# GpSimd's order in a decoder layer: rotations ahead of the first norm's roots, the context split behind the second rotation

## The chip, the core and the metric

The kernel runs on one core of a Trainium2 chip. The time is that of the device in microseconds (us) for one execution of the whole program; the median over several runs is compared. The core has five engines that run side by side, each through its own list of instructions, in order: TensorE (PE in the profile; its weight loads are PEld), VectorE (DVE), ScalarE (ACT), GpSimd (POOL) and SyncE (SP, which here issues the transfers). They meet only at semaphores. SBUF is the on-chip memory of 128 partitions, PSUM the memory that TensorE writes, in 8 banks.

## The reference

A decoder layer over 64 sequences of 128 tokens, width 256, in float32:

```
x = layernorm(x + self_attention(x))        # 16 heads of 16, rotary positions on q and k, causal
x = layernorm(x + cross_attention(x, ctx))  # both directions, mixed by a gate:
                                            #   g*char2sub + (1-g)*sub2char, g = sigmoid([c2s,s2c] Wg + bg)
x = layernorm(x + experts(x))               # RMS norm, router logits, each of 16 experts takes its
                                            #   512 best tokens, gelu MLP 256-1024-256, gated sum
```

`_layernorm(x) = (x - mean) / sqrt(var + 1e-5)`. The change lies in the part that does the first two lines and the router.

## The kernel before

`decoder_attention` (from line 72 on) works through 32 groups of G = 2 sequences ("batches" j = 0 and 1 of a group). It is a software pipeline written out by hand: every engine has a `body(i)`, one pass, and in pass i the stages of five groups stand side by side. Projection, rotation and split of group i+1, self-attention of group i, the first norm and the cross-attention's products of group i-1, cross-attention, gate and second norm of group i-2, router of group i-3. A pass has 8 units s = 0 to 7 (4 units of 4 heads for each batch), and `body` says in which unit an operation stands. Passes -2 to 3 are written out, 4 to 29 are a hardware loop, 30 to 34 are written out again. Nothing reorders the lists; what an engine waits for are the `need(engine, semaphore, count)` lines at the head of each helper.

Products in float32 are made from a high and a low part. Each operand is therefore split: a rounded copy, then the difference. On GpSimd `split_x` (lines 439, 441) does it for the inputs and `split_context` (450, 452) for the context `cT_raw`, which the load queue brings once per pass (`cT_loaded`); it is issued in SyncE's list behind the two loads of `xT_raw`, of which the second waits for `xT_ready`, GpSimd's split of the batch before.

The other work of GpSimd in a pass:

- `rope_products_of` and `rope_sums` (lines 462, 463, 474, 475) rotate queries and keys of group i+1, one batch at a time, from `qkb`, VectorE's evacuation of the projection (line 1143, unit 0 for batch 0 and unit 4 for batch 1). TensorE transposes the result (`roped`, line 610) in units 2 and 5.
- `norm1_root` (504, 506) makes 1/sqrt(var + eps) of group i-1 from VectorE's `mv1` (line 1211, units 0 and 3); VectorE's `norm1` (1221) then makes `x1`, which TensorE transposes at line 698 in unit 5.
- `gate_ends` (485, 486) makes the gate's difference and the sum base of group i-2, which `gate_and_stats` on VectorE (1296, 1299, 1301) reads in units 5 and 6.
- `keep_x1` (495), `norm2_roots` (517 to 527), `add_bias` (535).

Line 278 is a one-element operation that stands as a spacer ahead of some of them. TensorE's `features(i - 1, 1)` in unit 5 needs `cT_ready`, the split context.

Other lines that are spoken of: 1342 and 1343, four small writes of the router's probabilities in VectorE's unit 4, ahead of `v_out` (1151, the values of the self-attention) and of `norm1(i - 1, 1)`; on ScalarE 1078, the evacuation of the transposed router logits, which waits for `v_out`, and behind it 1046, the high part of the transposed mixture of batch 1; then 980 and 983, the transposed `x1`; VectorE's low part of `x1T` (1227) follows it. Line 795 is the transpose of the cross-attention's probabilities, line 804 their product with the values, line 641 the transpose of the self-attention's probabilities, line 838 the transpose of the router's normed rows, line 568 the helper of all split products.

The rest of the program (choice of tokens, experts, last norm) comes after all passes and is the same in both kernels.

Of the kernel before, what the change touches and what calls it, by code (L numbers as in the profile page):

```python
# [68 lines left out]
def decoder_attention(nc, d, qk_dram, x2_dram, rows_dram, logits_dram, probs):  # L69

    with ExitStack() as ctx:
# [338 lines left out]
        def _(pool):  # L411
# [31 lines left out]
            def split_context(g):  # L443

                if not exists(g):
                    return
                need(pool, cT_loaded, 16 * (g + 1))
                need(pool, xv_done, 2 * G * g)
                hold_pool(pool)
                pool.tensor_copy(cT[:, 0], cT_raw[:]).then_inc(cT_high, 1)  # L450
                pool.wait_ge(cT_high, g + 1)
                pool.tensor_tensor(cT[:, 1], cT_raw[:], cT[:, 0].bitcast(F32), ALU.subtract).then_inc(cT_ready, 1)
# [12 lines left out]
            def rope_sums(g, j):  # L465

                if not exists(g):
                    return
                n = G * g + j

                need(pool, qkT_done, n - 1)
                need(pool, rope_products, 2 * n + 2)
                r = roped[:, j].rearrange("p (h two k) -> p h two k", two=2, k=HD // 2)
                pool.tensor_tensor(r[:, :, 0], by_cos[:, :, 0], by_sin[:, :, 1], ALU.subtract)
                pool.tensor_tensor(r[:, :, 1], by_sin[:, :, 0], by_cos[:, :, 1], ALU.add).then_inc(rope_ready, 1)

            def gate_ends(g, j):

                if not exists(g):
                    return  # L480
                n = G * g + j
                need(pool, var2_ready, n - 1)
                need(pool, mixed_ready, n + 1)
                need(pool, kept, g + 1)
                pool.tensor_tensor(diff[:, j], mixed[:, j, 0], mixed[:, j, 1], ALU.subtract)
                pool.tensor_tensor(base[:, j], x1_kept[:, j], mixed[:, j, 1], ALU.add).then_inc(base_ready, 1)
# [10 lines left out]
            def norm1_root(g, j):  # L497

                if not exists(g):
                    return  # L500
                n = G * g + j
                need(pool, x1_ready, n - 1)
                need(pool, var1_ready, n + 1)
                pool.tensor_tensor(rstd1[:, j], mv1[:, j, 1:2], eps_col[:], ALU.add).then_inc(pool1, 1)  # L504
                need(pool, pool1, n + 1)
                pool.tensor_tensor(rstd1[:, j], rstd1[:, j], minus_half[:], ALU.pow).then_inc(rstd1_ready, 1)
# [30 lines left out]
            def body(i):  # L537
                if isinstance(i, int) and i == -1:
                    pool.wait_ge(first_loaded, 16 * len(FIRST_LOADS))
                if isinstance(i, int) and i == 0:  # L540
                    pool.wait_ge(later_loaded, 16 * len(LATER_LOADS))
                norm1_root(i - 1, 0)
                rope_products_of(i + 1, 0)
                rope_sums(i + 1, 0)
                split_x(i + 1, 1)
                split_context(i - 1)
                gate_ends(i - 2, 0)
                norm1_root(i - 1, 1)
                rope_products_of(i + 1, 1)
                rope_sums(i + 1, 1)  # L550
                gate_ends(i - 2, 1)
                split_x(i + 2, 0)
                keep_x1(i - 1)
                norm2_roots(i - 2)
                add_bias(i)
# [574 lines left out]
        def _(dve):  # L1130
# [82 lines left out]
            def norm1(g, j):  # L1213
                if not exists(g):
                    return
                n = G * g + j

                need(dve, kept, g)
                need(dve, x1T_done, g)
                need(dve, rstd1_ready, n + 1)  # L1220
                dve.tensor_scalar(x1[:, j], pre1[:, j], mv1[:, j, 0:1], rstd1[:, j], ALU.subtract, ALU.mult).then_inc(x1_ready, 1)
# [123 lines left out]
            def body(i):  # L1345
                for s in range(G * UNITS):
                    if s == 0:
                        qk_out(i + 1, 0)
                        values_out(i - 2, 0, 0)
                    if s == 2:  # L1350
                        v_out(i, 1)
                        for j in range(G):
                            router_maximum(i - 3, j)
                    if s == 3:
                        qkT_low(i + 1, 0)
                    if s == 4:
                        qk_out(i + 1, 1)
                        mixedT_low(i - 2, 0)
                    if s == 6:
                        qkT_low(i + 1, 1)  # L1360
                    if s % 2 == 0:
                        probs_out(*unit(i, s))
                    maxima(*unit(i, s + 2))
                    if s == 0:
                        values_out(i - 2, 1, 0)
                        norm1_stats(i - 1, 0)
                        cross_maxima(i - 2, 0)
                    if s == 1:
                        normalise_heads(i - 1, 1)
                        cross_maxima(i - 2, 1)  # L1370
                        norm1(i - 1, 0)
                    if s == 2:
                        cross_reciprocal(i - 2, 0)
                        heads_low(i - 1, 1)
                    if s == 3:
                        norm1_stats(i - 1, 1)
                        cross_reciprocal(i - 2, 1)
                    if s == 4:
                        for j in range(G):
                            router_probs(i - 3, j)  # L1380
                        v_out(i + 1, 0)
                        norm1(i - 1, 1)
                        gate_out(i - 2, 0)
                    if s == 5:
                        normalise_heads(i, 0)
                        mixedT_low(i - 2, 1)
                        x1T_low(i - 1)
                        gate_and_stats(i - 2, 0)
                        gate_out(i - 2, 1)
                    if s == 6:  # L1390
                        heads_low(i, 0)
                        values_out(i - 1, 0, 1)
                        gate_and_stats(i - 2, 1)
                    if s == 7:
                        values_out(i - 1, 1, 1)
                        for j in range(G):
                            norm2(i - 2, j)
                        for j in range(G):
                            rms_norm(i - 2, j)
                    if isinstance(i, int) and i == 0:  # L1400
                        fold_low(s)
                        low_parts(range(s - 1, s) if s in (3, 4, 5) else ())
# [826 lines left out]
```

## Time and profile before

| what | value |
|---|---|
| median of 3 runs | 1819.66 us (1816.43 to 1822.83) |
| the profiled execution | 1816.95 us, its span 1814.9 us |
| TensorE busy | 1554.8 us, 86% of the span |
| VectorE busy | 1416.1 us, 78% |
| ScalarE busy | 956.0 us, 53% |
| GpSimd busy | 1072.0 us, 59% |
| TensorE in the 40 slices | 5899999999999999999999999634469989999950 |
| GpSimd in the 40 slices | 4556656756666665675666663300078888888733 |

The attention passes fill the first 26 slices, some 1165 us. Each digit of a slice is an engine's busy share in tenths. There TensorE stands at 9 and GpSimd at 5 to 7. The times of the rows below are from one execution, and a start of 595.48 is counted from the start of the span.

### The profile page before, as it was taken

How to read it: one execution, taken by the hardware profiler on the slowest of the kernel's cores; microseconds unless marked ns; L12 is line 12 of the kernel's file. 1: busy time of each engine (PE TensorE's matmuls, PEld its weight loads, DVE VectorE, ACT ScalarE, POOL GpSimd, SP SyncE). 2: the span in 40 equal slices, each digit the busy share in tenths (PEclk: the TensorE clock that was granted, in tenths of full speed). 3: DMA queues.
4: the chain of work that ended last, by engine and by line, in shares of the span. 5: the costliest groups of instructions: out<-in, count | busy, mean ns of one | idle time of the engine just before them, and what ended most of it. 6: DMA issues, size and time to landing. Idle time of an engine off the chain costs nothing. (4 is left out here: it accounts for less than half of the span.)

```text
span 1814.9 us, 42582 instructions
## 1 busy us (share of the span) xinstructions
PE 1554.8 (86%) x12826; PEld 1390.8 (77%) x12826; DVE 1416.1 (78%) x3454; ACT 956.0 (53%) x2609; POOL 1072.0 (59%) x1467
## 2 busy tenths in 40 slices
PE   5899999999999999999999999634469989999950
PEld 4888988888888888888888888533458878778840
DVE  4578888888888888888888887568758777877835
ACT  2567666666665766666666666300334434433417
POOL 4556656756666665675666663300078888888733
PEclk8899999999999999999999999978779999999975
DMA  5334443443433334343343342010045444454428
GB/s 183 115 103 114 118 120 108 117 120 95 129 114 104 119 117 113 108 117 123 95 131 112 100 119 73 31 31 0 7 158 136 124 133 120 115 139 112 111 45 349
DMA packets 152994, 203.22 MB, mean 112 GB/s; under 512 B 27937, under 2 KB 130209, under 8 KB 147185
## 3 DMA queue, kind: packets, MB, share of 16 engines
q1 hardware_dynamic: 136880, 176.88, 31.3%
q0 software_dynamic: 14336, 17.35, 5.6%
q10 hardware_dynamic: 1728, 8.39, 1.1%
q8 instruction: 24, 0.39, 0.1%
q14 instruction: 26, 0.21, 0.0%
HBM read 134.28 MB, written 68.26 MB: 112 GB/s over the span
## 5 line engine op out<-in xcount | busy, mean ns | idle before, releaser
L937 ACT ACTIVATE probs_a<-bank,nmax 128x128 f32<-128x128 f32 x1024 | 297.7, 400 | 14.4 <-DVE nmax L1167 11.5
L1932 PE MATMUL cbank<-xeT,w 128*128 128x512 f32 x768 | 194.7, 411 | 33.4 <-ACT h_full L1986 27.9
L1986 ACT ACTIVATE h_full<-cbank,b 128x512 f32<-128x512 f32 x128 | 88.0, 688 | 236.3 <-PE cbank L1932 176.7
L1932 PEld LDWEIGHTS cbank<-xeT,w 128*128 128x128 f32 x768 | 148.6, 197 | 74.6 <-ACT h_full L1986 34.5
L1949 PE MATMUL cbank<-w,h 128*128 128x256 f32 x1536 | 183.0, 279 | 0.6 <-DVE h L2030 0.6
L1949 PEld LDWEIGHTS cbank<-w,h 128*128 128x128 f32 x1536 | 179.8, 188 | 1.9 <-DVE h L2030 1.0
L1167 DVE TENSOR_REDUCE nmax<-bank 128x4 f32<-128x512 f32 x256 | 174.6, 682 | 7.3 <-PE bank L626 5.8
L641 PE MATMUL bank<-ident,probs_a 128*128 128x128 f32 x1024 | 154.5, 274 | 0.8 <-ACT probs_T L947 0.7
L626 PE MATMUL bank<-kstack,qstack 128*128 128x256 f32 x512 | 151.2, 377 | 0.0
L641 PEld LDWEIGHTS bank<-ident,probs_a 128*128 128x128 f32 x1024 | 123.0, 142 | 13.6 <-ACT probs_T L947 1.2
L1884 POOL DMA_INDIRECT x_rows<-y,scatter_rows x64 | 106.7, 1667 | 18.2 <-issue 18.2
L2028 DVE CAST h<-h_full 128x512 fp32r<-128x512 f32 x128 | 88.9, 694 | 36.3 <-ACT h_full L1986 35.8
L568 PE MATMUL bank<-wqk,xT 128*128 128x512 f32 x384 | 106.0, 413 | 12.0 <-DVE wv L1135 9.8
L278 POOL TENSOR_TENSOR pool_pad<-eps_col 1x1 f32<-1x1 f32 x128 | 29.5, 231 | 133.8 <-DMA cT_raw<-in_cT 133.4
L626 PEld LDWEIGHTS bank<-kstack,qstack 128*128 128x128 f32 x512 | 98.2, 192 | 9.7
L568 PE MATMUL bank<-wg,mixedT 128*128 128x256 f32 x768 | 103.7, 283 | 2.3 <-DVE mixedT L1279 2.3
L568 PEld LDWEIGHTS bank<-wg,mixedT 128*128 128x128 f32 x768 | 95.7, 188 | 3.6 <-DVE mixedT L1279 3.1
L622 PE MATMUL bank<-mask,ident_bf 128*128 128x512 bf16 x256 | 97.8, 382 | 0.4 <-DMA kstack<-qk_halves 0.3
L462 POOL TENSOR_TENSOR by_cos<-qkb,rope_cos 128x512 f32<-128x512 f32 x64 | 81.5, 1274 | 25.6 <-DVE qkb L1143 25.6
L504 POOL TENSOR_TENSOR rstd<-mv,eps_col 128x1 f32<-128x1 f32 x64 | 12.2, 191 | 137.8 <-DVE mv L1211 137.8
L2030 DVE TENSOR_TENSOR h<-h_full,h 128x512 fp32r<-128x512 f32 x128 | 88.9, 694 | 4.4
L1176 DVE COPY probs_T<-bank 128x512 f32<-128x512 f32 x128 | 87.0, 680 | 5.2 <-PE bank L641 5.2
(258 smaller groups left out, 4431.4 us busy)
## 6 DMA issues: line engine op xcount, KB each, us to landing
qk_halves<-qkT SPq DMA_DIRECT2D x64, 512.0 KB, 2.8
w_raw<-in_w SPq DMA_DIRECT2D x32, 1024.0 KB
qstack<-qk_halves SPq DMA_DIRECT2D x192, 128.0 KB, 2.9
kstack<-qk_halves SPq DMA_DIRECT2D x384, 64.0 KB, 2.9
normed_rows<-row SPq DMA_DIRECT2D x64, 136.0 KB, 1.9
xT_raw<-in_xT SPq DMA_DIRECT2D x64, 128.0 KB, 2.4
xb<-in_x SPq DMA_DIRECT2D x32, 256.0 KB, 2.7
cT_raw<-in_cT SPq DMA_DIRECT2D x32, 256.0 KB, 3.3
```

The lines of the kernel that those rows point to most:

```text
L568: last = pe.matmul(out, stationary(a, c), moving(b, c), start=(k == 0 and c == 0), stop=(k == len(PASSES) - 1 and c == chunks - 1))
L622: pe.matmul(bank[t % 2][:], ident_bf[:], mask[:].rearrange("p h k -> p (h k)"), start=True, stop=False)
L626: last = pe.matmul(bank[t % 2][:, k * 2 * T:(k + 1) * 2 * T], qstack[:, j, tile, :], kstack[:, j, :, tile, :], start=False, stop=(k == 1))
L641: last = pe.transpose(bank[2][:, h * T:(h + 1) * T], probs_a[:, t, h], ident[:])
L937: last = act.activation(probs_a[:, t, h], bank[t % 2][:, h * T:(h + 1) * T], ACT.Exp, bias=nmax[:, UNITS * j + t, h:h + 1])
L1167: dve.tensor_reduce(out=nmax[:, UNITS * j + t], in_=bank[t % 2][:].rearrange("p (h k) -> p h k", h=HU), axis=AX_X, op=ALU.max, negate=True ...
L1884: pool.indirect_dma_start(sum_all, bass.IndirectOffsetOnAxis(ap=scatter_rows[:, k, q:q + 1], axis=0), y[:, k, q], None, compute_op=ALU.add ...
L1932: last = pe.matmul(bank[m % 2][:], w1[:, k, a, c, m * P:(m + 1) * P], xeT[:, b, c, :], start=(s == 0 and c == 0), stop=(s == 2 and c == DC ...
L1949: last = pe.matmul(bank[5 + q % 2][:, 0:D], h[:, k, a, m, q * P:(q + 1) * P], w2[:, k, b, m, :], start=(s == 0 and m == 0), stop=(s == 2 a ...
L1986: act.activation(h_full[:, m % 2], bank[m % 2][:], ACT.Gelu, bias=b1[:, k, m:m + 1]).then_inc(gelu_ready, 1)
L2028: dve.tensor_copy(h[:, k, 0, m], h_full[:, m % 2]).then_inc(h_high, 1)
L2030: dve.tensor_tensor(h[:, k, 1, m], h_full[:, m % 2], h[:, k, 0, m].bitcast(F32), ALU.subtract).then_inc(h_ready, 1)
```

## The change

GpSimd's list of a pass is put in another order: the rotation and the input split of the first batch now come before the root of the first batch; the root of the second batch follows at once; the context split and the first batch's gate ends stand behind the second rotation. On VectorE the norm of the first batch moves from unit 1 to unit 3, ahead of the statistics of the second batch. No instruction is added or removed, and TensorE, ScalarE and SyncE keep their lists.

```diff
                     pool.wait_ge(later_loaded, 16 * len(LATER_LOADS))
-                norm1_root(i - 1, 0)
                 rope_products_of(i + 1, 0)
                 rope_sums(i + 1, 0)
                 split_x(i + 1, 1)
-                split_context(i - 1)
-                gate_ends(i - 2, 0)
+                norm1_root(i - 1, 0)
                 norm1_root(i - 1, 1)
                 rope_products_of(i + 1, 1)
                 rope_sums(i + 1, 1)
+                split_context(i - 1)
+                gate_ends(i - 2, 0)
                 gate_ends(i - 2, 1)
...
                     if s == 1:
                         normalise_heads(i - 1, 1)
                         cross_maxima(i - 2, 1)
-                        norm1(i - 1, 0)
                     if s == 2:
                         cross_reciprocal(i - 2, 0)
                         heads_low(i - 1, 1)
                     if s == 3:
+                        norm1(i - 1, 0)
                         norm1_stats(i - 1, 1)
                         cross_reciprocal(i - 2, 1)
```

GpSimd's list in pass 2 of the kernel before, from the first root to the context split (x and xT are the inputs, cT the context, rstd the root, roped the rotated tile):

```order
L504 TENSOR_TENSOR rstd<-mv,eps_col 128x1
L506 TENSOR_TENSOR rstd<-rstd,minus_half 128x1
L462 TENSOR_TENSOR by_cos<-qkb,rope_cos 128x512
L463 TENSOR_TENSOR by_sin<-qkb,rope_sin 128x512
L474 TENSOR_TENSOR roped<-by_cos,by_sin 128x32x8
L475 TENSOR_TENSOR roped<-by_sin,by_cos 128x32x8
L278 TENSOR_TENSOR pool_pad<-eps_col 1x1
L439 CAST xT<-xT_raw 128x2x128
L441 TENSOR_TENSOR xT<-xT_raw,xT 128x2x128
L278 TENSOR_TENSOR pool_pad<-eps_col 1x1
L450 CAST cT<-cT_raw 128x512
L452 TENSOR_TENSOR cT<-cT_raw,cT 128x512
```

The first root stood ahead of the rotation, and the context split ahead of everything that belongs to the second batch.

The same engine and pass with the change, from the end of the first rotation's input split to the context split:

```order
L441 TENSOR_TENSOR xT<-xT_raw,xT 128x2x128
L504 TENSOR_TENSOR rstd<-mv,eps_col 128x1
L506 TENSOR_TENSOR rstd<-rstd,minus_half 128x1
L504 TENSOR_TENSOR rstd<-mv,eps_col 128x1
L506 TENSOR_TENSOR rstd<-rstd,minus_half 128x1
L462 TENSOR_TENSOR by_cos<-qkb,rope_cos 128x512
L463 TENSOR_TENSOR by_sin<-qkb,rope_sin 128x512
L474 TENSOR_TENSOR roped<-by_cos,by_sin 128x32x8
L475 TENSOR_TENSOR roped<-by_sin,by_cos 128x32x8
L278 TENSOR_TENSOR pool_pad<-eps_col 1x1
L450 CAST cT<-cT_raw 128x512
L452 TENSOR_TENSOR cT<-cT_raw,cT 128x512
```

Both roots now stand together, and four rotation instructions lie between them and the context split.

VectorE's list in a full pass with the change, from the maxima of unit 3 to the evacuation of the second batch's queries and keys:

```order
L1167 TENSOR_REDUCE nmax<-bank 128x4
L1221 TENSOR_SCALAR x<-pre,mv,rstd 128x256
L1205 TENSOR_TENSOR pre<-bank,xb 128x256
L1207 BN_STATS stats<-pre 128x6
L274 MEMSET dve_pad 1x1
L1211 BN_AGGR mv<-stats 128x2
L1273 RECIPROCAL xrec<-xsum 128x2
L1143 TENSOR_TENSOR qkb<-bank,bqkv 128x512
```

In the kernel before, L1221 stood 12 rows further up, directly ahead of `v_out`'s L1151 of unit 2; here it is ahead of the second batch's statistics.

## Rows read from the trace of the kernel before

**Rows 1.** Busy us of each engine (count), TensorE clock, DMA share, GB/s, loop stretch.
```profile
core 0: us, PE busy (x) PEld busy (x) DVE busy (x) ACT busy (x) POOL busy (x), PEclk, DMA share, GB/s
175.00:1045.00 870.00, 846.96 (x7557) 768.05 (x7556) 752.62 (x1876) 574.31 (x1827) 543.01 (x875) 1.00 0.38 114
```

**Rows 2.** The context tile, load queue: ns min/median/max, first and last start us.
```profile
L390 SPq MOVE cT_raw<-in_cT x26: 29/29/29, 174.7 to 1044.2; - x26
```

**Rows 3.** Waits from 200 to 1150 us: total us, times, longest.
```profile
POOL pool_pad L278 <- DMA cT_raw<-in_cT: 116.8, 27, 4.6
...
PE bank L838 <- DVE qkb L1143: 13.4, 25, 0.6
PE bank L610 <- POOL roped L475: 10.3, 26, 0.5
```

**Rows 4.** Timeline of TensorE, one pass: start us, us, operation, [idle before, releaser].
```profile
588.98 0.44 PE L795 MATMUL bank<-ident,xprobs 128*128 128x128 f32 x2
...
590.04 0.63 PE L610 MATMUL bank<-ident,roped 128*128 128x128 f32 x4 [0.40 <-POOL roped L475]
...
591.37 0.60 PE L641 MATMUL bank<-ident,probs_a 128*128 128x128 f32 x4
...
602.08 1.66 PE L568 MATMUL bank<-cT,wx 128*128 128x256 f32 x12
```

**Rows 5.** Timeline of TensorE in a pass that has no rotations.
```profile
1109.94 0.44 PE L795 MATMUL bank<-ident,xprobs 128*128 128x128 f32 x2
...
1110.91 1.13 PE L804 MATMUL bank<-shared,xprobs_T 128*128 128x256 f32 x4 [0.32 <-ACT xprobs_T L1024]
1112.04 0.63 PE L641 MATMUL bank<-ident,probs_a 128*128 128x128 f32 x4
```

**Rows 6.** Timeline of GpSimd, the pass of rows 4.
```profile
585.10 0.19 POOL L504 TENSOR_TENSOR rstd<-mv,eps_col 128x1 f32<-128x1 f32 x1 [3.94 <-DVE mv L1211]
...
585.90 1.28 POOL L462 TENSOR_TENSOR by_cos<-qkb,rope_cos 128x512 f32<-128x512 f32 x1
...
595.48 0.18 POOL L278 TENSOR_TENSOR pool_pad<-eps_col 1x1 f32<-1x1 f32 x1 [4.31 <-DMA cT_raw<-in_cT]
...
596.29 1.28 POOL L452 TENSOR_TENSOR cT<-cT_raw,cT 128x512 fp32r<-128x512 f32 x1
...
599.71 1.27 POOL L462 TENSOR_TENSOR by_cos<-qkb,rope_cos 128x512 f32<-128x512 f32 x1
...
603.04 0.74 POOL L475 TENSOR_TENSOR roped<-by_sin,by_cos 128x256 f32<-128x256 f32 x1
```

**Rows 7.** Timeline of VectorE, the same pass.
```profile
594.64 0.18 DVE L1211 BATCH_NORM_AGGREGATE mv<-stats 128x2 f32<-128x6 f32 x1
...
595.27 0.69 DVE L1143 TENSOR_TENSOR qkb<-bank,bqkv 128x512 f32<-128x512 f32 x1 [0.37 <-PE bank L568]
...
599.38 0.43 DVE L1151 TENSOR_TENSOR v_aug<-bank,bqkv 128x256 f32<-128x256 f32 x1
599.87 1.26 DVE L1221 TENSOR_SCALAR x<-pre,mv,rstd 128x256 f32<-128x256 f32 x1
...
604.25 0.77 DVE L1227 TENSOR_TENSOR x1T<-x1T_raw,x1T 128x512 fp32r<-128x512 f32 x1 [0.86 <-ACT x1T L983]
...
606.60 0.43 DVE L1301 BATCH_NORM_STATS2 stats<-pre 128x6 f32<-128x256 f32 x1
```

**Rows 8.** Two lines of VectorE, 200 to 1150 us: ns min/median/max.
```profile
L1221 DVE TENSOR_SCALAR x<-pre,mv,rstd x56: 402/656/1267, 205.2 to 1144.7; 128x256 f32<-128x256 f32 x56
...
L1343 DVE TENSOR_SCALAR probs<-lexp,lrec x56: 221/232/789, 215.5 to 1144.3; 128x16 f32 x50, 128x16 f32<-128x16 f32 x6
```

**Rows 9.** Timeline of ScalarE, the pass of rows 4.
```profile
599.92 0.37 ACT L1078 ACTIVATE lgT<-bank 16x256 f32<-16x256 f32 x1 [1.21 <-DVE v_aug L1151]
600.65 0.60 ACT L1046 ACTIVATE mixedT<-bank 128x512 fp32r<-128x512 f32 x1 [0.36 <-PE bank L814]
```

**Rows 10.** Timeline of VectorE in the next pass without rotations.
```profile
1147.90 0.69 DVE L1227 TENSOR_TENSOR x1T<-x1T_raw,x1T 128x512 fp32r<-128x512 f32 x1 [0.76 <-ACT x1T L983]
...
1149.50 0.43 DVE L1301 BATCH_NORM_STATS2 stats<-pre 128x6 f32<-128x256 f32 x1
```

## The prediction

> **What bounds the kernel now.** I read the page first, then the busy times of the stretch in which the loop over the sequences repeats, then the waits of that stretch, and last the timelines of the four engines over one pass. In the repeating stretch TensorE is busy 846.96 of 870 us and its clock is granted in full [rows 1]. The address move ahead of the context load stands once in each of the 26 passes that are a loop, from 174.7 to 1044.2 us, so a pass takes 869.5 / 25 = 34.78 us [rows 2]. The time outside these passes (token choice, experts, last norm) is not touched.
>
> In the waits the largest numbers belong to GpSimd: 27 times, 116.8 us in all, it sat 4.3 us in front of the context split until the context had landed [rows 3]. That engine is not the bound; what counts is TensorE's idle time. There are two gaps per pass: 13.4 us over 25 times for the bank that VectorE's query/key evacuation frees (behind the router norm), and 10.3 us over 26 times for the rotated queries and keys of the first sequence [rows 3]. So 0.4 to 0.6 us per pass hangs on the rotation that the change makes earlier, and as much on VectorE's chain at the end of the pass.
>
> **The two sides of the move on GpSimd.** All times below are those of one pass of the before trace. Today the first root starts at 585.10 and the rotation behind it at 585.90, a root being 0.80 us [rows 6]; the rotated tile is there about 4.0 us later (a rotation lasts from 599.71 to 603.04 + 0.74, thus 4.07 [rows 6]), and TensorE starts its transposes at 590.04 after 0.40 us of idle time [rows 4]. With the change the rotation waits only for the evacuated queries and keys, which are ready near 582.1, and ends near 586.1. This wait disappears. What TensorE meets next is ScalarE. The last pass with this attention work, which has no rotation, shows it: its cross transposes start at 1109.94, the weighing waits 0.32 us on ScalarE's copy of the transposed probabilities, and the next probability transposes start at 1112.04, 2.10 us after the cross transposes [rows 5]. In an ordinary pass these are 588.98 and 591.37, 2.39 us apart [rows 4]. So the release of the rotation gives 0.29 us, not the whole gap: ScalarE's four exponentials behind that copy take its place.
>
> The price comes at the context split. It starts at 595.48 and its last instruction ends at 596.29 + 1.28 = 597.57, 2.09 us in all [rows 6]; TensorE wants the context product at 602.08 and does not wait for it [rows 4]: 4.5 us of cover. Behind the second rotation: the moved norm costs VectorE 0.34 us (the row below less the usual overlap) ahead of the second batch's statistics, whose variance starts at 594.64 today [rows 7] and is ready near 595.16 then; the root makes 0.80 of it, 596.05; the query/key evacuation, at 595.27 + 0.69 today [rows 7], is ready just before; rotation 4.0, split 2.08: 602.15. TensorE, 0.29 earlier, would be there at 601.8 and starts near 602.2, as loads of weights follow a GpSimd signal by about 0.1. That is a new wait of 0.4 us and TensorE is 0.15 us later than today from there. So on TensorE alone: 0.29 won, 0.4 lost. The 0.15 us is swallowed by the gap of about 0.6 us at the end of the pass, unless VectorE's chain moves too.
>
> **What is hidden.** The first rotation is followed by the second sequence's split of the inputs; it must wait for the value projection, which ends near 587.6, and is still 2 us ahead of today's. The context load behind it on the load queue then starts earlier as well, so the context has landed long before the split; GpSimd's 4.3 us wait moves to the second root. The first root ends near 589.8 and its norm now stands at 593.6: no wait. The gate's first difference and sum come 4.6 us later (about 602.1 to 603.5 in place of 597.5 to 598.9); VectorE needs them at 604.9: hidden by 1.4 us. The moved norm takes 0.40 to 1.27 us, 0.66 in the median [rows 8]; at its new place GpSimd waits, so I take the low end. It leaves the early unit, where VectorE's evacuation of the values becomes 0.5 us earlier, and nothing waits for that any more.
>
> **What decides: VectorE's and ScalarE's chain to the end of the pass.** The gap at the end of the pass is set by: transposed mixture out on ScalarE at 600.65, first norm transposed and split, VectorE's low part of it at 604.25, gate and statistics to 606.60 and on without a pause to the router norm and the query/key evacuation [rows 7, 9]. Anything that moves this moves each pass by as much. ScalarE's evacuation of the router logits starts at 599.92 after 1.21 us of waiting for VectorE's values, and the mixture follows at 600.65 after another 0.36 [rows 9]. The values start on VectorE at 599.38 [rows 7], behind four small writes of router probabilities. These writes last 0.22 us at best and 0.79 at worst [rows 8], and the norm behind them lasts 1.26 from 599.87, that is until 0.15 after the GpSimd rotation product that started at 599.71 (1.27 long) has ended [rows 6, 7]. 
>
> Today only two of the four writes meet a long GpSimd instruction, as the tiny roots lie beside the others. With the change all four lie beside the second rotation (596.05 to 600.1, no gap over 0.1 us). I take the bounds: no write blocked, values 0.5 us earlier than today; every write blocked to the end of a rotation instruction, the last at 600.1, values at about 600.0, 0.6 later; the last write and the norm behind it caught by the context split, values 1.3 later. I take 0.6, nearest to what the rows show of back-to-back instructions. Of this 0.36 is idle time ahead of the mixture and 0.07 overlap: mixture +0.17 us. At the tail the low part and two gate steps run from 604.25 to 606.60 today, 2.35 us; in a pass without rotations the same takes from 1147.90 to 1149.50, 1.60 us [rows 7, 10], so 0.75 us is blocking. With the change GpSimd stands at the second gate sum until 604.9 and in the input split until 606.2, so the steps are still met: between 0.1 less and 0.5 more than today; I take +0.08. The sum is 0.25 us per pass. It counts in the 29 passes (3 before the loop) that hold both the rotation and the router norm: 7.3 us. The passes without rotations have the context split some microseconds early still: 0, within 1 us.
>
> The Trainium skill, "SBUF — State Buffer", section "Who interferes with whom", states the rule behind those long instructions: VectorE and GpSimd share a port pair under an exclusive lock, held for a whole instruction, by a two-port mode or two SBUF inputs of VectorE. The trace agrees (0.22 against 0.79 for the same write [rows 8]). Counted with that rule alone, each of the small writes waits out one instruction; it speaks against laying the split of 1.27 us there, and gives the third rival below.
>
> **The number.** The profiled execution took 1816.95 us (span 1814.9), so 1824.2 for it; the median of the three runs shown, 1819.66, is 2.7 above it: 1827 us.
>
> **Rivals.**
> - The chain gains (other side, not slower). If the writes slip between the rotation's instructions and the logits are out at once, the mixture follows TensorE, 0.25 us earlier; 29 x -0.25 = -7 us, 1812. It decides at values no later than 599.4. For it: the rotation's two parts are 0.1 us apart and a 16-column write is short. Against: writes are blocked today already.
> - Nothing. Stall traded for stall, the chain within 0.2 us of today: 1820.
> - VectorE caught by the split. If the norm of the second batch is issued after 600.8, it waits to 602.1, against 601.13 today; TensorE's transposes of the norm start near 602.4 instead of 601.7, the logits and the mixture come 0.85 later: 29 x 0.85 = +25 us, 1844. It decides at one more blocked write than I count.
> - The change does what it says in full: the rotation's gap, 0.4 to 0.6 us per pass, goes and nothing follows: 29 x -0.5 = -15 us, 1805. Against it stands the pass without rotations, which shows 0.29 [rows 5].
>
> **Chances.** Forecast (+0.05 to +0.5 per pass) 0.45, nothing 0.20, chain gains 0.20, caught 0.10, full gain 0.05. A measurement of this kernel can tell about 0.3%, 5.5 us. Of the forecast 0.35 lies above +5.5 us and 0.10 inside; of the chain's gain 0.15 is faster by more, 0.05 inside (two hundredths go from there to faster for a gain at the tail). That makes faster 0.22, same 0.33, slower 0.45. The forecast's own range is 1821 to 1834; the whole range 1812 to 1844.
>
> **What would show it.** After the change GpSimd's waits for the context are gone, and its wait for the variance (second root) is some 5 us per pass. TensorE's wait for the rotated tile is gone; a wait for the context's split of about 0.4 us appears in each pass, or a wait for the norm. The probability transposes come 2.1 us behind the cross transposes. ScalarE's wait for VectorE's values grows from 1.2 to about 1.8 us, the small writes show a median near 0.7 us, and the pass is 35.0 us between two context loads. The prediction is wrong if the pass is below 34.6 us, if the values stay at their place, or if TensorE's gap at the end of the pass shrinks by more than its new one costs.

## The result and the profile after

The changed kernel takes 1831.29 us in the median of 9 runs (1823.43 to 1840.59), against 1819.66 us for the kernel before in as many runs on the same chip. The ratio is 1.0064 with a 95% interval of 1.0043 to 1.0085, a loss of 11.6 us. The profiled execution took 1835.52 us, its span 1833.6.

The address move ahead of the context load tells the length of a pass of the loop (columns as in [rows 2]):

```profile
L390 SPq MOVE cT_raw<-in_cT x26: 29/29/29, 171.6 to 1051.5; - x26
```

(1051.5 - 171.6) / 25 = 35.20 us, 0.42 more than the 34.78 of [rows 2]. The clock granted from 175 to 1045 us is 1.00 in both traces, so the passes can be compared. Over the 29 passes that hold both the rotation and the router norm (two before the loop, 26 in it, one behind) this is 12.2 us, about the loss of 11.6. Counted in the traces by the first cross transposes (line 795) of each pass, these 29 take 11.4 us more: 0.1 less in the first two, 10.6 more in the 26 of the loop and 0.9 more in the last.

The two passes behind them, which hold no rotation, take 3.0 us more in this trace. Its granted clock fell to 0.91 between 1140 and 1160 us, where it was 1.00 in the kernel before. In the run merged_writes (below), which has the same GpSimd order and a clock of 1.00 there, they take 0.4 us more. What of the 3.0 us belongs to the change is therefore not settled.

The waits of the stretch from 200 to 1160 us:

```profile
POOL rstd L504 <- DVE mv L1211: 161.1, 30, 8.5
...
ACT lgT L1078 <- DVE v_aug L1151: 48.9, 26, 2.0
...
POOL pool_pad L278 <- PE bank L568: 42.2, 26, 1.7
...
PE bank L838 <- DVE qkb L1143: 17.7, 25, 0.7
...
PEld bank L641 <- ACT probs_a L937: 7.6, 25, 0.3
...
PE bank L814 <- ACT shared L1037: 4.1, 25, 0.2
```

GpSimd's wait for the context (116.8 us in [rows 3]) is gone, and so is TensorE's wait for the rotated tile (10.3 us there). In their place GpSimd waits for the second batch's variance and for the value projection, and TensorE for ScalarE's exponentials and for ScalarE's mixture of the first batch (line 1037, transposed at line 814). TensorE's gap at the end of the pass has grown from 13.4 to 17.7 us.

TensorE over one pass of the changed kernel (columns as in [rows 4]):

```profile
592.94 0.44 PE L795 MATMUL bank<-ident,xprobs 128*128 128x128 f32 x2
...
593.43 0.60 PE L610 MATMUL bank<-ident,roped 128*128 128x128 f32 x4
...
594.95 0.66 PE L641 MATMUL bank<-ident,probs_a 128*128 128x128 f32 x4
...
597.14 0.65 PE L814 MATMUL bank<-ident,shared 128*128 128x128 f32 x4 [0.16 <-ACT shared L1037]
...
599.03 0.60 PE L641 MATMUL bank<-ident,probs_a 128*128 128x128 f32 x4
...
606.26 1.67 PE L568 MATMUL bank<-cT,wx 128*128 128x256 f32 x12
```
```profile
606.25 1.48 PEld L568 LDWEIGHTS bank<-cT,wx 128*128 128x128 f32 x12 [0.21 <-issue]
```

and the same place in the kernel before, more rows than in [rows 4] and one of ScalarE:

```profile
593.19 0.64 PE L814 MATMUL bank<-ident,shared 128*128 128x128 f32 x4
...
595.07 0.60 PE L641 MATMUL bank<-ident,probs_a 128*128 128x128 f32 x4
```
```profile
592.22 0.90 ACT L1037 ACTIVATE shared<-bank,xrec 128x256 f32<-128x256 f32 x2
```

I count from the cross transposes (line 795). The probability transposes of unit 3 come after 2.01 us, 2.39 before: 0.38 us won. Those of unit 4 come after 6.09 us in both kernels (599.03 - 592.94 and 595.07 - 588.98). The gain is given back within a unit, at line 814: it starts after 4.20 us here (597.14) and after 4.21 before (593.19). The context product comes after 13.32 us, 13.10 before [rows 4]: 0.22 lost. The weight loads ahead of it stand still for 0.21 us. The profile puts this down to no engine ("issue"), but the context split ends at 604.85 + 1.28 = 606.13 (GpSimd's rows below), 0.12 ahead of the load, so I read it as the wait for the split.

VectorE, the same pass (columns as in [rows 7]):

```profile
598.93 0.18 DVE L1211 BATCH_NORM_AGGREGATE mv<-stats 128x2 f32<-128x6 f32 x1
...
601.96 0.66 DVE L1342 TENSOR_SCALAR row<-lexp,lrec 128x16 f32<-128x16 f32 x1
602.54 0.22 DVE L1343 TENSOR_SCALAR probs<-lexp,lrec 128x16 f32 x1
...
602.86 0.57 DVE L1342 TENSOR_SCALAR row<-lexp,lrec 128x16 f32<-128x16 f32 x1
603.35 0.77 DVE L1343 TENSOR_SCALAR probs<-lexp,lrec 128x16 f32 x1
604.03 0.41 DVE L1151 TENSOR_TENSOR v_aug<-bank,bqkv 128x256 f32<-128x256 f32 x1
604.36 0.56 DVE L1221 TENSOR_SCALAR x<-pre,mv,rstd 128x256 f32<-128x256 f32 x1
...
608.37 1.10 DVE L1227 TENSOR_TENSOR x1T<-x1T_raw,x1T 128x512 fp32r<-128x512 f32 x1 [1.01 <-ACT x1T L983]
609.39 0.74 DVE L1296 SCALAR_TENSOR_TENSOR diff<-gate_z,diff 128x256 f32<-128x256 f32 x1
610.16 0.84 DVE L1299 SCALAR_TENSOR_TENSOR pre<-diff,base 128x256 f32<-128x256 f32 x1
611.04 0.43 DVE L1301 BATCH_NORM_STATS2 stats<-pre 128x6 f32<-128x256 f32 x1
```

GpSimd beside it:

```profile
600.07 1.28 POOL L462 TENSOR_TENSOR by_cos<-qkb,rope_cos 128x512 f32<-128x512 f32 x1
...
603.36 0.73 POOL L475 TENSOR_TENSOR roped<-by_sin,by_cos 128x256 f32<-128x256 f32 x1
...
604.85 1.28 POOL L452 TENSOR_TENSOR cT<-cT_raw,cT 128x512 fp32r<-128x512 f32 x1
...
608.17 0.74 POOL L486 TENSOR_TENSOR base<-x_kept,shared 128x256 f32<-128x256 f32 x1
608.87 0.64 POOL L278 TENSOR_TENSOR pool_pad<-eps_col 1x1 f32<-1x1 f32 x1
609.46 0.39 POOL L439 CAST xT<-xT_raw 128x256 fp32r<-128x256 f32 x1
609.92 0.80 POOL L441 TENSOR_TENSOR xT<-xT_raw,xT 128x256 fp32r<-128x256 f32 x1
```

Three of the four small writes end within 0.05 us of a rotation instruction, and one slips through in 0.22 us. So the engines do not meet at semaphores alone: VectorE and GpSimd also hold each other up while both work on SBUF. It goes the other way too: the one-element spacer (line 278) lasts 0.64 us beside VectorE's low part, where it took 0.18 in [rows 6]. The values start at 11.09 us after the cross transposes, 10.40 before. At the end the low part starts at 608.37 beside GpSimd's second gate sum and lasts 1.10 us; the two gate steps then meet the cast and the subtraction of the input split. From the low part to the statistics it is 2.67 us, 2.35 in [rows 7]. The statistics (line 1301) start 18.10 us after the cross transposes; before it was 17.62 in the pass of the rows. The second batch's variance (line 1211) starts 5.99 us after them, 5.66 before [rows 7]: 0.33 later, by the moved norm.

ScalarE, the same pass:

```profile
604.56 0.37 ACT L1078 ACTIVATE lgT<-bank 16x256 f32<-16x256 f32 x1 [1.88 <-DVE v_aug L1151]
604.84 0.57 ACT L1046 ACTIVATE mixedT<-bank 128x512 fp32r<-128x512 f32 x1
```

The logits wait 1.88 us in place of 1.21 [rows 9], and the mixture starts 11.90 us after the cross transposes, 11.67 before: 0.23 later.

### The profile page after: what moved, and what is told of

Read it like the earlier page. It is cut to its first block and busy times, and to the rows that moved or that the text cites. A ratio compares the mean times of both kernels' runs of the same rounds, so it can differ in the third digit from the quotient of the medians.

```text
span 1833.6 us, 42582 instructions
## 1 busy us (share of the span) xinstructions
PE 1581.9 (86%) x12826; PEld 1402.9 (77%) x12826; DVE 1411.0 (77%) x3454; ACT 954.3 (52%) x2609; POOL 1068.4 (58%) x1467
## 5 line engine op out<-in xcount | busy, mean ns | idle before, releaser
L504 POOL TENSOR_TENSOR rstd<-mv,eps_col 128x1 f32<-128x1 f32 x64 | 12.2, 190 | 179.5 <-DVE mv L1211 179.5
L517 POOL TENSOR_TENSOR rrms<-mv,eps_col 128x2 f32<-128x2 f32 x32 | 6.2, 195 | 150.1 <-DVE mv L1305 150.1
```

## The experiments

Each row is one kernel; the pass is taken from the same address move as above, since it tells more than a time whose noise is 0.3%. The ratio is to the kernel before on the same chip, whose medians were 1818.15, 1820.97 and 1818.01 us in the three sets of experiments. Each kernel of the experiments ran 10 times, except gpsimd_only (5) and writes_behind_norm, bias_early_before and free_tail (4 each).

| kernel | us per pass | median us | ratio (95%) |
|---|---|---|---|
| before | 34.78 | 1819.66 | 1 |
| the change | 35.20 | 1831.29 | 1.0064 (1.0043 to 1.0085) |
| norm_only | 34.79 | 1818.38 | 0.998 (0.9956 to 1.0004) |
| gpsimd_only | 36.30 | 1862.35 | 1.0211 (1.016 to 1.0261) |
| writes_behind_norm | 35.91 | 1851.6 | 1.0147 (1.0096 to 1.0197) |
| context_in_gap | 34.44 | 1808.14 | 0.9942 (0.9906 to 0.9978) |
| gate_ends_in_gap | 34.87 | 1822.78 | 1.0022 (0.9994 to 1.0051) |
| merged_writes | 35.22 | 1825.95 | 1.0033 (1.001 to 1.0056) |
| context_in_gap_merged | 34.44 | 1805.23 | 0.9927 (0.9902 to 0.9952) |
| merged_before | 34.83 | 1817.82 | 0.9991 (0.9973 to 1.0009) |
| bias_early | 34.34 | 1806.08 | 0.9925 (0.9893 to 0.9958) |
| bias_early_before | 34.09 | 1797.66 | 0.9897 (0.9824 to 0.9969) |
| free_tail | 33.96 | 1792.2 | 0.9843 (0.9783 to 0.9903) |

### The two halves of the change

**norm_only**: only the norm moves on VectorE.

```diff
                     if s == 1:
-                        norm1(i - 1, 0)
                     if s == 3:
+                        norm1(i - 1, 0)
                         norm1_stats(i - 1, 1)
```

> The VectorE half of the change alone: norm1 of the first batch in unit 3, GpSimd's list as before. Theory L (the loss sits on VectorE's chain, because its small writes, the second batch's norm and the gate steps meet GpSimd's rotation and input split): GpSimd's list is unchanged, but the second root still waits behind the context split, so VectorE only works 0.34 us more ahead of statistics that are not awaited; pass within 0.1 us of 34.78, time 1820. Theory C (the loss is the late context split alone, 0.22 us of waiting on TensorE): same, 34.8. Theory N (the loss comes from the norm standing ahead of the second statistics, 0.34 us later root and rotation): pass 35.0 to 35.2, time 1828 to 1831.

The pass is 34.79 us. Theory N falls for GpSimd's old list: the norm ahead of the second statistics costs nothing there. In that list the second root stands behind the context split, so GpSimd does not feel that the variance is late. In the changed kernel GpSimd waits for this variance (0.33 us later, see above), and all its work to the end of the pass hangs on it. What the norm's new place costs there, no run tells by itself.

**gpsimd_only**: the changed kernel with that norm back in unit 1.

```diff
                         cross_maxima(i - 2, 1)
+                        norm1(i - 1, 0)
...
                     if s == 3:
-                        norm1(i - 1, 0)
                         norm1_stats(i - 1, 1)
```

> The GpSimd half alone: its list as after the change, the first batch's norm left in VectorE's unit 1. The first root ends near 1.8 us after the point where VectorE would start the norm, so VectorE stands still there and with it the values, the router logits and the maxima behind it. All theories: slower than the full change, pass 35.4 to 36.2 us, time 1838 to 1860; if it is within 0.2 us of 35.20, moving the norm was worth nothing.

36.30 us and 1862.35 us, both a little more than expected. VectorE stands still for the root, and TensorE for the values behind it; one row of VectorE's timeline and one of the waits:

```profile
607.27 0.41 DVE L1221 TENSOR_SCALAR x<-pre,mv,rstd 128x256 f32<-128x256 f32 x1 [1.94 <-POOL rstd L506]
```
```profile
PE bank L610 <- DVE v_aug L1151: 41.4, 26, 1.6
```

So the move of the norm is what makes the new GpSimd order bearable; it is worth 1.1 us a pass. The loss comes with GpSimd's order, though the 0.33 us by which the norm delays the second root may be a part of it.

### What in that order costs the time

**writes_behind_norm**: the small writes go behind the norm of the second batch.

```diff
                     if s == 4:
-                        for j in range(G):
-                            router_probs(i - 3, j)
                         v_out(i + 1, 0)
                         norm1(i - 1, 1)
+                        for j in range(G):
+                            router_probs(i - 3, j)
                         gate_out(i - 2, 0)
```

> The full change, with the four small router writes moved behind the values and the second batch's norm in VectorE's unit 4. Theory L: the values start about 1.3 us earlier than in the changed kernel (2.2 us early instead), ScalarE's logits no longer hold the mixture, which starts when TensorE's transposes are done: 0.23 us earlier than after the change; pass 34.95 to 35.05 instead of 35.20, time about 1825. Theory C: the context split is where it was, pass stays at 35.20, time 1831.

The values and the mixture moved as expected, yet the pass grew to 35.91 us, where theory L expected 34.95 to 35.05 and theory C 35.20: both missed. VectorE's timeline:

```profile
609.59 0.43 DVE L1151 TENSOR_TENSOR v_aug<-bank,bqkv 128x256 f32<-128x256 f32 x1 [0.90 <-PE bank L568]
...
611.79 1.25 DVE L1342 TENSOR_SCALAR row<-lexp,lrec 128x16 f32<-128x16 f32 x1
...
613.64 0.41 DVE L1287 TENSOR_TENSOR gate_z<-bank,bg 128x256 f32<-128x256 f32 x1
```

The writes are now the ones that meet the context split; a write of 16 columns lasts 1.25 us. The gate's evacuation behind them comes at 613.64, and TensorE, whose context product needs that bank, waits 0.99 us for it:

```profile
614.11 1.68 PE L568 MATMUL bank<-cT,wx 128*128 128x256 f32 x12 [0.99 <-DVE gate_z L1287]
```

**merged_writes**: one reciprocal and two products for both batches, in place of two and four.

```diff
-                dve.reciprocal(lrec[:, j], lsum[:, j]).then_inc(lrec_ready, 1)
-                dve.tensor_scalar(row[:, j, D:ROW], lexp[:, j], lrec[:, j], None, ALU.mult)
-                dve.tensor_scalar(probs[:, bass.ts(n, 1), :]..., lexp[:, j], lrec[:, j], None, ALU.mult).then_inc(row_ready, 1)
+                dve.reciprocal(lrec[:], lsum[:]).then_inc(lrec_ready, 1)
+                both = lrec[:].to_broadcast([P, G, E])
+                dve.tensor_tensor(row[:, :, D:ROW], lexp[:], both, ALU.mult)
+                dve.tensor_tensor(probs[:, bass.ts(g, G), :], lexp[:], both, ALU.mult).then_inc(row_ready, 2)
```

> The full change, with the router's six small instructions in VectorE's unit 4 merged for both batches: one reciprocal and two products in place of two reciprocals and four products. Theory L: two products meet the rotation instead of four, the values start 0.6 to 0.9 us earlier than in the changed kernel, the mixture on ScalarE goes back to TensorE's pace (0.23 us earlier), and unlike in the run with the writes moved nothing is pushed ahead of the gate; pass 34.9 to 35.1, time 1823 to 1828. Theory C: pass 35.2, time 1831.

The pass stayed at 35.22 us, outside what theory L expected. In this trace a pass has its cross transposes at 625.06; ScalarE and VectorE:

```profile
636.73 0.60 ACT L1046 ACTIVATE mixedT<-bank 128x512 fp32r<-128x512 f32 x1 [0.94 <-PE bank L814]
```
```profile
640.33 1.29 DVE L1227 TENSOR_TENSOR x1T<-x1T_raw,x1T 128x512 fp32r<-128x512 f32 x1 [0.86 <-ACT x1T L983]
...
643.19 0.43 DVE L1301 BATCH_NORM_STATS2 stats<-pre 128x6 f32<-128x256 f32 x1
```

The mixture is back at 11.67 us and waits for TensorE again; the low part starts at 15.27 us, where it started before. But it now lasts 1.29 us instead of 1.10, and the statistics start at 18.13 us, as in the changed kernel (18.10). GpSimd's second gate sum runs from 640.33 in this trace, and VectorE is let through only when it ends (640.33 + 0.74). Whether VectorE arrives 0.16 us sooner or later is the same. This part of my theory falls: the blocked writes are real, but they do not lengthen this pass. The other two runs with the merge say the same:

**merged_before** is that edit on the kernel before, **context_in_gap_merged** on the kernel below.

> The kernel before with the merged writes alone. In it the mixture on ScalarE waits for TensorE and not for the values (0.36 us of idle time there), so by theory L the writes have cover and the merge is worth under 0.1 us a pass; 34.7 to 34.8 us, time 1816 to 1820. If it gains 0.3 us or more, the writes cost the kernel before as much as the changed one and are not what the change brought.

> The context split between the two roots and the merged writes together. Theory L: both gains add: 34.44 us of the first minus 0.2, so a pass of 34.1 to 34.3 us, time 1799 to 1805, until TensorE's own work of about 33.9 us is the bound. Theory C: the writes do nothing, 34.44, time 1808.

34.83 against 34.78, and 34.44 against 34.44. The second is outside the 34.1 to 34.3 of theory L: the two gains do not add.

**gate_ends_in_gap**: the first batch's gate ends go where GpSimd waits for the variance; the context split stays late.

```diff
                 norm1_root(i - 1, 0)
+                gate_ends(i - 2, 0)
                 norm1_root(i - 1, 1)
...
                 split_context(i - 1)
-                gate_ends(i - 2, 0)
                 gate_ends(i - 2, 1)
```

> The full change, but the gate ends of the first batch stand between the two roots; the context split stays behind the second rotation. TensorE still waits for the context as in the changed kernel (about 0.2 us per pass), only GpSimd's work at the end of the pass is 1.4 us shorter. Theory L (the loss sits where VectorE's gate steps and small writes meet GpSimd): the gate steps fall from 2.67 us to 1.9 to 2.1, the values stay 0.7 us late; pass 34.5 to 34.8 us, time 1811 to 1820. Theory C (the loss is TensorE's wait for the late context): pass 35.1 to 35.3, time 1829 to 1833.

34.87 us: 0.33 of the 0.42 us are back with the context as late as ever (TensorE reaches the product 0.2 us after it would like to, as in the changed kernel). Theory C falls as the cause of the loss in this kernel. The gain is smaller than theory L said (34.5 to 34.8 us, 1811 to 1820 us): GpSimd's input split now meets the low part, and its kept copy (line 495) the first gate step, which lasts 0.96 us and not 0.42:

```profile
603.52 0.96 DVE L1296 SCALAR_TENSOR_TENSOR diff<-gate_z,diff 128x256 f32<-128x256 f32 x1
```
```profile
603.59 0.60 POOL L495 COPY x_kept<-x 128x512 f32<-128x512 f32 x1
```

**context_in_gap**: the context split goes into that same gap.

```diff
                 norm1_root(i - 1, 0)
+                split_context(i - 1)
                 norm1_root(i - 1, 1)
                 rope_products_of(i + 1, 1)
                 rope_sums(i + 1, 1)
-                split_context(i - 1)
```

> The full change, but the context split stands between the two roots, where GpSimd waits 5.4 us for the variance in the changed kernel. The context has landed about 2 us before that variance, so the second rotation is not delayed, TensorE does not wait for the context, and GpSimd's gate ends and input split are 2.1 us earlier at the end of the pass. Theory L: the values stay late (0.7 us, they meet the same rotation), the mixture is 0.2 late, but VectorE's gate steps (2.67 us after the change, 2.35 before) fall to about 1.8: pass 34.4 to 34.6, time 1808 to 1814. Theory C: TensorE's 0.22 us wait goes, pass back to 34.8 to 35.0, time 1820 to 1825.

34.44 us, 0.58% faster than the kernel before (the time lies in the expected range, and theory C's 34.8 to 35.0 is excluded). VectorE's gate part:

```profile
595.22 1.06 DVE L1227 TENSOR_TENSOR x1T<-x1T_raw,x1T 128x512 fp32r<-128x512 f32 x1 [1.12 <-ACT x1T L983]
596.21 0.41 DVE L1296 SCALAR_TENSOR_TENSOR diff<-gate_z,diff 128x256 f32<-128x256 f32 x1
596.65 0.42 DVE L1299 SCALAR_TENSOR_TENSOR pre<-diff,base 128x256 f32<-128x256 f32 x1
597.11 0.43 DVE L1301 BATCH_NORM_STATS2 stats<-pre 128x6 f32<-128x256 f32 x1
```

1.89 us in place of 2.67: GpSimd is done with its work at 595.73 and the gate steps run clean.

Put side by side, the place of those statistics, counted from the cross transposes, gives the length of the pass. It is 17.71 us before (mean of 17.62 and 17.80 in two passes), 18.10 after, 18.13 with merged writes, 17.78 with the gate ends in the gap, 17.34 with the context there. The passes are 34.78, 35.20, 35.22, 34.87, 34.44: the rest is 17.07 to 17.10 us in all five. It is 17.09 us, in the mean over the loop, in gpsimd_only and writes_behind_norm too, whose passes are 1.1 and 0.7 us longer than that of the change. So the pass is VectorE's chain from these statistics over the second norm's roots and the router rows to the next query/key evacuation, plus a fixed piece.

### The chain taken away

If that is so, shortening the chain elsewhere must let the loss of the change vanish or show what else is in it. **bias_early** (changed kernel) and **bias_early_before** (kernel before) move GpSimd's bias additions, which run beside the two router rows, ahead of the roots:

```diff
                 need(pool, x_loaded, 16 * (g + 1))
+                if exists(g - 2):
+                    need(pool, var2_ready, G * (g - 2) + 1)
...
-                norm2_roots(i - 2)
                 add_bias(i)
+                norm2_roots(i - 2)
```

> The full change, with GpSimd's two bias additions ahead of the second norm's roots, held back until VectorE has the first gate variance; today they run beside VectorE's two router-norm rows, which take 1.7 us for two. The context split and the gate steps stay as in the changed kernel, so TensorE's wait for the context stays too. Theory L2 (a pass is as long as VectorE's chain from the gate steps over the router norm to the query/key evacuation; whatever GpSimd instruction it meets lengthens it): the rows fall to 0.9 us for two, the pass from 35.20 to 34.4 to 34.6, where TensorE's gap behind the rows (0.7 us) is used up; time 1808 to 1815. Theory C (the late context sets the loss): pass 35.2, time 1831.

> The kernel before with the bias additions moved in the same way. Theory L2: its pass falls from 34.78 by the gap of 0.6 to 0.8 us behind the rows, less what the release of the rotation then costs, since the rotation hangs on the same evacuation: 34.1 to 34.4 us, time 1799 to 1808. With the changed kernel's 34.4 to 34.6 beside it, the change would still be a loss of 0.2 to 0.3 us per pass when the chain at the end is short; if both come out equal, the loss was the chain alone.

34.34 and 34.09 us. The router row falls from a median of 894 ns in the changed kernel to 482, and the wait of line 838 for VectorE's evacuation has left TensorE's list of waits. In the first trace (lines are two higher there, as the edit adds two):

```profile
PEld bank L816 <- ACT shared L1039: 10.4, 27, 0.4
PEld bank L643 <- ACT probs_a L939: 7.5, 25, 0.3
```

and in the second the wait for the rotated tile (line 612) is the one of weight:

```profile
PE bank L612 <- POOL roped L475: 8.4, 26, 0.4
```

The change still costs 0.25 us per pass. That is close to the 0.22 us by which TensorE reaches the context product later, and it is tempting to call it theory C. The trace of bias_early speaks against it. VectorE's evacuation and TensorE's loads for the transposes of the router's rows (line 840 there), one pass:

```profile
608.11 0.68 DVE L1145 TENSOR_TENSOR qkb<-bank,bqkv 128x512 f32<-128x512 f32 x1
```
```profile
608.93 0.42 PEld L840 LDWEIGHTS bank<-ident,row 128*128 128x128 f32 x4
```

The loads start 0.14 us after the evacuation ends (608.79), as in the changed kernel (0.13: 621.19 and 621.32), and in every pass of the loop it is 0.13 to 0.14. So VectorE's chain still lets TensorE go; the wait is only too short for the list. The statistics stand where they stood, 18.09 us after the cross transposes, and the rest is 16.24, shorter by the 0.84 us that the two router rows gave back. In bias_early_before the statistics stand at 17.79 in the mean: 0.30 us of the chain, again. There TensorE is the later one in somewhat less than half of the passes (its loads start up to 0.31 us after the evacuation), which takes the difference to 0.25. TensorE arrives less than 0.15 us ahead of the chain in bias_early, so its late context would cost about as much if the chain were shorter still. No run shows that: theory C is neither shown nor excluded for such a kernel.

**free_tail**: context split in the gap, bias additions and the kept copy behind the first gate variance and ahead of the roots.

```diff
                 norm1_root(i - 1, 0)
+                split_context(i - 1)
                 norm1_root(i - 1, 1)
...
-                split_context(i - 1)
...
-                keep_x1(i - 1)
-                norm2_roots(i - 2)
                 add_bias(i)
+                keep_x1(i - 1)
+                norm2_roots(i - 2)
```

> Context split between the two roots, bias additions ahead of the second norm's roots (held until the first gate variance), the kept copy of the first norm behind them: all of GpSimd's work off the places where VectorE's chain runs. Theory L2: the chain is 0.8 us shorter at the rows and 0.3 at the gate steps, so TensorE is the bound; its gap of 0.28 to 0.5 us behind the rows goes: pass 34.0 to 34.2 us from 34.44, time 1794 to 1801. If VectorE's chain were not the bound there, 34.44, 1808.

33.96 us per pass and 1792.2 us, 1.57% faster than the kernel before. Here TensorE is the bound: its loads for line 840 start 0.9 us after VectorE's evacuation in most passes of the loop (0.66 in the others), and not 0.13. The low part and the gate steps (lines two higher) run clean in every pass:

```profile
621.10 0.69 DVE L1229 TENSOR_TENSOR x1T<-x1T_raw,x1T 128x512 fp32r<-128x512 f32 x1 [1.05 <-ACT x1T L985]
621.71 0.42 DVE L1298 SCALAR_TENSOR_TENSOR diff<-gate_z,diff 128x256 f32<-128x256 f32 x1
```

This is the shortest pass of the study; its time and that of bias_early_before, four runs each, are not told apart by their intervals.

## Why the prediction was right or wrong

The forecast was 1827 us, slower by 7.3; measured is 1831.29, slower by 11.6, inside the forecast's own range of 1821 to 1834. Which way it went and what set it were named: VectorE's chain at the end of the pass, lengthened by GpSimd's instructions beside it. The division of the sum was not right: of its 0.25 us, 0.17 stood on a term that proved to be worth nothing, and the term that was put at 0.08 carries the loss. That the total came out near the measured one is in part luck.

- *The rotation's wait goes, and ScalarE takes its place.* Right. I said the probability transposes come 2.10 us behind the cross transposes, from the pass without rotations [rows 5]; they come at 2.01. The rival that reckoned the whole gap as gain falls.
- *That gain of 0.29 us is kept by TensorE.* Wrong. 0.38 was won and was lost before the next unit to ScalarE's mixture of the first batch. The pass without rotations would not have shown it, as it has no wait there. ScalarE's rows of the kernel before would have: line 1037 ends at 592.22 + 0.90 = 593.12 and TensorE's line 814 starts at 593.19, so TensorE was already up against ScalarE there, and ScalarE's start of 3.24 us after the cross transposes is the same in both kernels (596.18 with the change). Net: nothing.
- *The context split is late, TensorE waits 0.4 us for it and is 0.15 later than today.* Right in kind: the split ends where the sum had it (13.19 us after the cross transposes, 13.17 forecast), but as TensorE has no gain to bring along, it waits 0.21 and not 0.4, and is 0.22 later and not 0.15. That this is swallowed by the gap at the end of the pass: right, gate_ends_in_gap shows it.
- *What is hidden.* Right: GpSimd waits for the value projection ahead of the input split, the wait for the context has moved to the second root (5.38 us), the gate's first ends are in time, the moved norm runs in 0.40 us at its new place.
- *Small writes blocked, values 0.6 us later, mixture 0.17 later.* The sizes are nearly right, 0.69 and 0.23. As a term of the sum it is wrong: merged_writes takes these 0.23 us away and the pass stays.
- *The gate steps at the end, +0.08 us.* This is the term that was mis-sized. They take 0.32 us more (2.67 against 2.35), and as they end when GpSimd lets them, the position of the statistics carries the whole loss: +0.39 us against the mean of two passes of the kernel before, for a pass that is 0.42 longer. I had bounded it by 0.5, and took the low value because the mixture term had already been counted. The sum also had the input split end 17.2 us after the cross transposes; it ended at 17.78 (609.92 + 0.80), because the spacer ahead of it, beside VectorE's low part, took 0.64 us.
- *29 passes, and 0 within 1 us for those without rotations.* The count is right, though two of them stand before the loop and one behind, not three before: the traces give 11.4 us for the 29. The two passes without rotations took 3.0 us more in the profiled execution, at a lower granted clock, and 0.4 in merged_writes; the first is outside what I allowed, and its cause is open.
- The rival in which the chain gains 0.25 us a pass did not come about; its condition, values no later than today, did not hold. context_in_gap gained 0.34 us a pass, but in another way: its values are as late as in the changed kernel (590.88 in a pass whose cross transposes start at 579.68, 11.20 us), and the gain lies in the gate steps. The rival in which VectorE is caught by the context split did not come about either: one write slipped through in 0.22 us and the norm behind the values ran in 0.56. writes_behind_norm made it happen, through a small write in place of the norm, and cost 0.7 us a pass.

The rule cited from the Trainium skill, "SBUF — State Buffer", section "Who interferes with whom" (an exclusive lock for a whole instruction) holds in these runs for GpSimd's long instructions: the median of the write at line 1343 went from 232 ns [rows 8] to 767 ns with GpSimd's rotation beside it, and the evacuations from PSUM kept their 0.41 us. It did not show beside GpSimd's one-column roots (last section).

## What to carry to other kernels

Where two engines take turns at SBUF, as VectorE and GpSimd do here, place decided more than length: list for each instruction on the chain that sets the end which instruction of the other engine runs beside it, and move the other's work into the stretches where that chain waits. In this case delays ahead of such a meeting did not add to it, as the later wait absorbed the earlier one (merged_writes: 0.16 us sooner at the low part, 0.03 us later behind it); sum only what moves the last of them. When a wait vanishes from the list, look at the distance between release and start before you call the chain gone (bias_early: still 0.14 us in every pass). And when a wait is removed, follow the engine that is freed through at least the next two waits, and set against them the gain.

## What was not expected of the hardware

A blocked VectorE instruction does not have to wait for GpSimd to run dry. In the changed kernel the second of four writes, 16 columns wide, ran in its clean 0.22 us between two rotation instructions that stand 0.08 us apart (601.31 + 1.28 and 602.67), while the others ended with the instruction that they met. And GpSimd's root instructions on one column, up to 0.56 us long, did not hold the same writes: the two that ran beside them in the kernel before took 0.24 and 0.23 us, the shortest that line 1343 shows being 0.22 [rows 8]. The second of them, beside line 506, which runs from 599.17 for 0.56 us:

```profile
599.23 0.23 DVE L1343 TENSOR_SCALAR probs<-lexp,lrec 128x16 f32 x1
```
